# Half exchange and row scales of a convolution block: from TensorE to DMA

### What is the reference?

```
def _ssm_kernel(A_re, A_im, C_re, C_im, log_dt, L):
    dt = exp(log_dt);  dtA = dt[:, None] * (A_re + 1j * A_im)
    K = (C_re + 1j * C_im) * (exp(dtA) - 1.0) / (A_re + 1j * A_im)
    vand = exp(dtA[:, :, None] * arange(L))
    return 2.0 * einsum('chn,hnl->chl', K, vand).real

# x: (2, 128, 256, 256) f32; 64 modes; k1, k2 (128, 512): one per image axis, forward and backward
u = group_norm(x, 32 groups, eps=1e-5)
y = irfft(rfft(u) * (fft(k1) outer rfft(k2)))[:256, :256]   # a separable long convolution of each channel
out = x + y + D * u
```

### What does the change do?

For parts 1 to 7 the exchange of partition halves is done by two DMAs of 64 partitions from `osc` into `g_b`, and VectorE multiplies from there (`k` = 1 first, then `k` = 0 in place). The norms `l1` are stored to DRAM and read back to all 128 partitions into `l1_both` in place of the matmul; `y_scales` stands one turn later. Part 0 stays with TensorE.

```diff
 SECOND = {... 
-          "mod": (2, 3, 3), "prod": (4, 5, 5), "swap": 6, "a": (5, 6), "b": (7, 7), "sum": (8, 8),
-          "mode": 10, "rows": 11, "high": 12, "low": 12, "y": 13, "ybc": 14}
+          "mod": (2, 3, 3), "prod": (4, 5, 5), "a": (5, 6), "b": (7, 7), "sum": (8, 8),
+          "mode": 10, "rows": 11, "high": 12, "low": 12, "ybc": 15}
 LATER = {...
-         "mod": (8, 9, 9), "prod": (10, 11, 12), "swap": 13, "a": (13, 14), "b": (15, 16), "sum": (18, 19),
-         "mode": 21, "rows": 22, "high": 23, "low": 24, "y": 25, "ybc": 26}
+         "mod": (8, 9, 9), "prod": (10, 11, 12), "a": (13, 14), "b": (15, 16), "sum": (18, 19),
+         "mode": 21, "rows": 22, "high": 23, "low": 24, "ybc": 27}
+    l1_dram = nc.dram_tensor("l1_rows", [PARTS, P], F32, kind="Internal")
+        l1_both = sb("l1_both", [P, 2 * PART])
+        def l1_count(c):
+            return 3 * c + 1 if c else 0
...
 @block.sync
+            def exchange(c):
+                sp.wait_ge(g_tab, 3 * c + 1)
+                sp.wait_ge(g_sum, 2 * (c - 1))
+                for to, of in ((slice(0, N), slice(N, P)), (slice(N, P), slice(0, N))):
+                    sp.dma_start(g_b[to, c % 2, 0:HIGH * 2 * PART], osc[of, c % 2, 0:HIGH * 2 * PART]
+                                 ).then_inc(g_moved, 16)
+            def store_scales(c):
+                sp.wait_ge(g_l1, l1_count(c) + 2)
+                sp.dma_start(l1_dram.ap()[c], l1[:, 0]).then_inc(g_l1out, 16)
+            def spread_scales(c):
+                sp.wait_ge(g_l1out, 16 * c)
+                sp.wait_ge(g_ybc, 2 * c)
+                sp.dma_start(l1_both[:, :], bass.AP(l1_dram, c * P, [[0, P], [32, STRIPS], [1, PART // 2]])
+                             ).then_inc(g_l1back, 16)
...
-                if U == 6:
-                    store_rows(1)
-                if U % 8 == 6 and U > 6 and U // 8 + 1 < PARTS:
+                if U == 3:
+                    exchange(1)
+                if U % 8 == 0 and U and U // 8 + 1 < PARTS:
+                    exchange(U // 8 + 1)
+                if U % 8 == 6 and U // 8 + 1 < PARTS:
                     store_rows(U // 8 + 1)
+                    store_scales(U // 8 + 1)
                 if U % 2 == 0 and U and U // 2 + 1 < G:
                     sp.wait_ge(s2_done, 4 * U)
                     if U % 8 == 6:
                         sp.wait_ge(g_vout, out_count(U // 8 + 2))
                     load_w(U // 2 + 1)
+                if U % 8 == 6 and U // 8 + 1 < PARTS:
+                    spread_scales(U // 8 + 1)
...
 @block.gpsimd
             def part_sum(c, k):
-                pool.wait_ge(g_gb, 2 * c + k + 1)
+                pool.wait_ge(g_gb, 2 * c + 2 - k)
...
                     for k in counted(at["sum"], r):
-                        part_sum(c, k)
+                        part_sum(c, 1 - k)
...
 @block.tensor
-            def exchange(c):
-                pe.wait_ge(g_tab, 3 * c + 1)
-                pe.wait_ge(g_ybc, 2 * c)
-                pe.matmul(gen_ps[:, 0:HIGH * 2 * PART], swap[:, :], flat(osc, c, 0), start=True, stop=True
+            def exchange_first():
+                pe.wait_ge(g_tab, 1)
+                pe.matmul(gen_ps[:, 0:HIGH * 2 * PART], swap[:, :], flat(osc, 0, 0), start=True, stop=True
                           ).then_inc(g_swap, 1)
...
             def mode_sums(c):
+                if c:
+                    pe.wait_ge(g_row, c)
+                if c == 1:
+                    pe.wait_ge(g_ybc, 2)
...
-            def y_factor(c):
-                pe.wait_ge(g_l1, 4 * c + 4)
+            def y_factor_first():
+                pe.wait_ge(g_l1, 4)
...
-                    if r == at["swap"]:
-                        exchange(c)
                     if r == at["mode"]:
                         mode_sums(c)
-                    if r == at["y"]:
-                        y_factor(c)
...
 @block.vector
             def part_b(c, k):
-                dve.wait_ge(g_swap, c + 1)
-                dve.tensor_tensor(g_of(g_b, c)[:, k], swapped, factor(c, 1, k), ALU.mult).then_inc(g_gb, 1)
+                dve.wait_ge(g_moved, 32 * c)
+                if k == 0:
+                    dve.wait_ge(g_gb, 2 * c + 1)
+                dve.tensor_tensor(g_of(g_b, c)[:, k], g_of(g_b, c)[:, 0], factor(c, 1, k), ALU.mult
+                                  ).then_inc(g_gb, 1)
...
             def rows_out(c):
+                if c > 1:
+                    dve.wait_ge(g_l1out, 16 * (c - 1))
...
             def rows_low(c):
+                if c:
+                    return
                 dve.tensor_scalar(l1_diag[:, :].rearrange("p (q r) -> p q r", q=STRIPS), ...
...
             def y_scales(c):
-                both_axes = gen_ps[:, 0:2 * PART].rearrange("p (a e h) -> p a e h", a=2, e=2)
+                scales, by = (l1_both, 1) if c else (gen_ps, P)
+                both_axes = scales[:, 0:2 * PART].rearrange("p (a e h) -> p a e h", a=2, e=2)
-                dve.wait_ge(g_yps, c + 1)
+                if c:
+                    dve.wait_ge(g_l1back, 16 * c)
+                else:
+                    dve.wait_ge(g_yps, 1)
...
                 for k in counted(at["b"], r):
-                        part_b(c, k)
+                        part_b(c, 1 - k)
```

More of the change, by code:

```diff
@@ L187, in conv_block @@
         g_swap = sem("exchanged_in_psum")
+        g_moved = sem("exchanged_in_g_b")
         g_ga = sem("g_a_ready")
@@ L193, in conv_block @@
         g_l1 = sem("row_scale_chain")
+        g_l1out = sem("row_scales_stored")
+        g_l1back = sem("row_scales_broadcast")
         g_vhi = sem("v_hi_ready")
@@ L814, in _ @@
             ins.then_inc(s_first, 1)
-            exchange(0)
+            exchange_first()
             pe.wait_ge(s_kdup, 2)
@@ L824, in _ @@
             ins.then_inc(s_kturn, 1)
-            y_factor(0)
+            y_factor_first()
             pe.wait_ge(s_turned, 2)
@@ L898, in fractions, with part_b_first @@
                                          ALU.subtract, ALU.subtract).then_inc(g_frac, 1)
+            def part_b_first(k):
+                dve.wait_ge(g_swap, 1)
+                dve.tensor_tensor(g_of(g_b, 0)[:, k], swapped, factor(0, 1, k), ALU.mult).then_inc(g_gb, 1)
             def part_b(c, k):
-                dve.wait_ge(g_swap, c + 1)
-                dve.tensor_tensor(g_of(g_b, c)[:, k], swapped, factor(c, 1, k), ALU.mult).then_inc(g_gb, 1)
+                dve.wait_ge(g_moved, 32 * c)
[3 more added lines that the diff above has]
+                                  ).then_inc(g_gb, 1)
             def rows_out(c):
@@ L914, in rows_high @@
             def rows_high(c):
-                dve.wait_ge(g_l1, 4 * c + 1)
-                dve.wait_ge(g_yps, c)
+                dve.wait_ge(g_l1, l1_count(c) + 1)
                 dve.tensor_scalar(l1[:, :], l1[:, :], TINY, 1.0 / T_SCALE, ALU.max, ALU.mult).then_inc(g_l1, 1)
-                dve.wait_ge(g_l1, 4 * c + 2)
+                dve.wait_ge(g_l1, l1_count(c) + 2)
                 dve.reciprocal(rl1[:, :], l1[:, :]).then_inc(g_l1, 1)
-                dve.wait_ge(g_l1, 4 * c + 3)
+                dve.wait_ge(g_l1, l1_count(c) + 3)
                 dve.wait_ge(g_vout, out_count(c))
@@ L939, in y_scales @@
             def y_scales(c):
-                both_axes = gen_ps[:, 0:2 * PART].rearrange("p (a e h) -> p a e h", a=2, e=2)
+                scales, by = (l1_both, 1) if c else (gen_ps, P)
+                both_axes = scales[:, 0:2 * PART].rearrange("p (a e h) -> p a e h", a=2, e=2)
                 half = y_half[:, :].rearrange("p (e h) -> p e h", e=2)
-                dve.wait_ge(g_yps, c + 1)
-                dve.tensor_scalar(half, both_axes[:, 0], Y_SCALE * (P * T_SCALE) ** 2, None, ALU.mult
+                if c:
+                    dve.wait_ge(g_l1back, 16 * c)
+                else:
+                    dve.wait_ge(g_yps, 1)
+                dve.tensor_scalar(half, both_axes[:, 0], Y_SCALE * (by * T_SCALE) ** 2, None, ALU.mult
                                   ).then_inc(g_ybc, 1)
@@ L1111, in _ @@
             dve.wait_ge(s_firsted, 1)
-            part_b(0, 0)
-            part_b(0, 1)
+            part_b_first(0)
+            part_b_first(1)
             for k in range(2):
```

### What does the profiler show before the change?

The page is one execution under the profiler, slowest core; times in us unless marked ns, Lnnn a source line. Parts: engine busy times, 40 slices in busy tenths (PEclk is TensorE's granted clock), DMA queues, the critical chain, the costliest instruction groups (busy, mean ns, idle before and its releaser), DMA issues.

```text
span 747.1 us, 17570 instructions
## 1 busy us (share of the span) xinstructions
PE 712.7 (95%) x6806; PEld 626.6 (84%) x6806; DVE 590.8 (79%) x1041; ACT 531.3 (71%) x669; POOL 630.1 (84%) x778
## 2 busy tenths in 40 slices
PE   1499989999999999999999999999999999999997
PEld 1388878888888888888888888888888888888886
DVE  8887978778977799777987789777997777875544
ACT  6889667766787677766887667876777667666651
POOL 1288999989989899899989899898989987877770
PEclk9999999999999999999999999999999999999999
DMA  8465686976878866878668767778768788645442
GB/s 312 163 174 208 188 245 215 295 238 223 259 245 268 251 213 220 274 235 277 232 229 266 234 220 243 267 249 270 212 216 271 238 266 250 231 146 170 139 144 115
DMA packets 134786, 170.14 MB, mean 228 GB/s; under 512 B 2992, under 2 KB 68784, under 8 KB 134704
## 3 DMA queue, kind: packets, MB, share of 16 engines
q1 hardware_dynamic: 134704, 169.03, 70.1%
HBM read 101.39 MB, written 67.63 MB: 226 GB/s over the span
## 4 chain that ended last, share of the span: by engine, by line
PE 87%; POOL 6%; ACT 2%; issue 2%; DMA 1%; DVE 1%; SPq 0%; POOLq 0%; ACTq 0%
PE z_ps L726 42%; PE y_ps L744 42%; POOL xl L433 2%; POOL t_sb L443 2%; DMA x_sb<-in_x 1%; PE gen_ps L772 1%; POOL ang L390 1%; PE y_ps L751 1%; ACT u_sb L524 1%; PE gen_ps L760 1%; PE st_ps L706 0%; POOL r L409 0%; ACT zh L609 0%; ACT u_sb L519 0%; POOL osc L390 0%
## 5 line engine op out<-in xcount | busy, mean ns | idle before, releaser
L726 PE MATMUL z_ps<-W,xh 128*128 128x256 f16 x2048 | 346.5, 274 | 2.5 <-POOL xl L433 2.5
L744 PE MATMUL y_ps<-W,zh 128*128 128x256 f16 x2048 | 345.6, 273 | 1.2 <-DVE t_sb L885 1.1
L433 POOL TENSOR_TENSOR xl<-u_sb,xh 128x1024 f16<-128x1024 f32 x128 | 274.5, 2144 | 42.6 <-ACT xh L601 37.7
L726 PE MATMUL z_ps<-W,xl 128*128 128x256 f16 x1024 | 279.5, 273 | 0.0
L744 PE MATMUL y_ps<-W,zl 128*128 128x256 f16 x1024 | 277.5, 271 | 0.0
L872 DVE SCALAR_TENSOR_TENSOR zl<-z_ps,zh 128x512 f16<-128x512 f32 x256 | 164.6, 685 | 139.4 <-ACT zh L609 139.4
L609 ACT ACTIVATE zh<-z_ps 128x1024 f16<-128x1024 f32 x128 | 130.8, 1022 | 137.0 <-PE z_ps L726 134.9
L726 PEld LDWEIGHTS z_ps<-W,xh 128*128 128x128 f16 x2048 | 199.5, 99 | 29.1 <-POOL xl L433 2.8
L744 PEld LDWEIGHTS y_ps<-W,zh 128*128 128x128 f16 x2048 | 196.3, 97 | 30.1 <-DVE zl L872 1.6
L443 POOL TENSOR_SCALAR t_sb<-x_sb,t_coef 128x512 f32<-128x512 f32 x256 | 203.0, 804 | 0.0
L885 DVE SCALAR_TENSOR_TENSOR t_sb<-y_ps,y_bc,t_sb 128x512 f32<-128x512 f32 x256 | 180.1, 742 | 3.5 <-PE y_ps L744 3.0
(11 more groups left out here) (136 smaller groups left out, 339.8 us busy)
## 6 DMA issues: line engine op xcount, KB each, us to landing
x_sb<-in_x SPq DMA_DIRECT2D x64, 1024.0 KB, 6.4
out<-t_sb SPq DMA_DIRECT2D x63, 1024.0 KB, 5.6
W<-v_rows SPq DMA_DIRECT2D x31, 1032.0 KB, 8.4
W<-v_rows SPq DMA_DIRECT2D x8, 129.0 KB, 3.3
out<-t_sb SPq DMA_DIRECT2D x2, 512.0 KB, 2.7
v_rows<-v SPq DMA_DIRECT2D x32, 16.0 KB
c_in<-in_coefs SPq DMA_DIRECT2D x1, 256.0 KB, 2.7
a_in<-in_params SPq DMA_DIRECT2D x1, 129.0 KB, 2.2
```

What stands on the lines that cost most here:

```text
L433: pool.tensor_tensor(xl[:, n % 4], u_sb[:, n % 4], xh[:, n % 4], ALU.subtract).then_inc(xl_done, 1)
L726: ins = pe.matmul(z_ps[:, n % 2, i, L * t:L * t + L], u[:, n % 4, 2 * i + s, t, :], W[:, g % 2, row + half, s:s + L], start=n_mm == 0, sto ...
L744: ins = pe.matmul(y_ps[:, i, L * s:L * s + L], z[:, n % 2, 2 * i + t, s, :], W[:, w, row + half, t:t + L], start=n_mm == 0, stop=n_mm == 5)
```

### How long did it take before?

| | |
|---|---|
| median of 3 runs | 747.89 us (746.87 to 748.82) |
| profiled execution: its own time | 749.14 us |
| profiled execution: span of the trace | 747.1 us |
| granted TensorE clock, mean | 0.997 |
| busy: TensorE, weight loads | 95%, 84% |
| busy: VectorE, ScalarE, GpSimd | 79%, 71%, 84% |
| DMA, main queue, share of 16 engines | 70.1% |

### What was predicted before the run?

The prediction took TensorE to bound the kernel where the change acts (chain 87% PE): 747.9 us, less 4.0 for work taken off TensorE, plus 0.2 given back, made 744.1 us, range 742.7 to 747.2.

### Did it help?

New time over old: 1.0385, so slower.

The changed kernel takes 775.53 us (median of 4 runs, 774.03 to 780.54) against 747.38 us for the kernel before (median of 4 runs, three of them those of the table above): a ratio of 1.0385, 95% interval 1.0334 to 1.0436. The profiled execution took 776.51 us, its span is 774.5 us (747.1 before), and the mean granted TensorE clock is 0.988 (0.997 before).

A forecast was written before the change was run, and what follows sets the result against it.

The forecast's parts named there:

- Work taken off TensorE comes off the end, one for one: Between two products, parts 1 to 7: exchange 0.43 us and y factor 0.14 us leave TensorE per part, 4.0 us saved.
- The exchange by DMA is hidden: Sync queue: parts 2 to 7 issued some 22 us before VectorE reads, transfers landing in 5.6 to 8.4; part 1 with room.
- The scales take 13 to 15 us to be stored, to pass behind `W` and to land: Sync queue: near 17 us available, about 4 us for the store and 8.4 for `W`; a few us of room.
- The named rival: Late scales behind `W`: VectorE's wait delays z_lo, TensorE idles about 1 us in each of seven parts, 750.9 us; slower 0.10.

### Why was the prediction wrong?

The prediction said 744.1 us, from 742.7 to 747.2; the kernel took 775.5 us.

Main cause: the store of the row scales to DRAM, 128 pieces of 4 bytes from 128 partitions, sits just ahead of a load of `W` in the same queue and holds it up. It takes about 8 us; meanwhile, at part 5, the DMA engines carry 12 to 21 GB/s, where before they carried 304 some 2 us after `W`'s issue. `W` lands 11.6 to 13.5 us after its issue, where the same seven loads landed in 5.6 to 7.2 us before, and TensorE waits for it once in each of seven parts, 23.9 us in all. In four of these the clock was lowered after the wait, for another 7.4 us. With the store left out and the rest of the change in place the kernel took 743.44 us; with only the 32 needed scales stored, by four stores of 8 pieces, it took 743.20 us, where the whole change took 775.53; with the store kept and the read-back left out it took 787.59 us.

Point by point:

- Work taken off TensorE comes off the end, one for one: 0.43 us for the exchange and 0.14 for the y factor in each of seven parts, 4.0 us. Right within the noise, once the store is out of the way: by the ratios 3.6 us (interval 2.2 to 4.9) with four short stores and 3.4 us (2.2 to 4.6) without the store, by the medians 3.0 and 2.7. The change did give this, and lost some 32 us elsewhere.
- The exchange by DMA is hidden. Right for parts 2 to 7. Part 1's, with little room, was awaited by VectorE for 3.2 us, and TensorE's waits for results grew from 1.1 to 2.8 us. With the exchange alone moved to DMA the kernel gained 2.3 us (1.5 to 3.1) of the 3.0 that seven exchanges cost on TensorE.
- The scales take 13 to 15 us to be stored, to pass behind `W` and to land, tight but with room. This is the step that failed. It priced the store like the stores of the rows, by the 4 us from those to the load of `W` (3.0 to 4.0 in the trace), although they move runs of 2 KB and this one single 4-byte elements: the store took 7.8 to 9.0 us, and the scales 15 to 17 in all. For `W` it took the median of all its loads, 8.4 us, where these seven took 5.6 to 7.2 before. And it asked only whether the scales would be late for VectorE. The question was what they stand in front of. The load of `W` comes right behind them, and had little room: in the seven parts it landed 5.5 to 7.9 us later than before, and 2.6 to 4.2 us of that became waits of TensorE.
- It would be slower if the scales came so late that VectorE's wait held up z_lo. Scales did come late, and VectorE waited 20.3 us for them in seven parts, but off the path: at part 2 its wait ended at 231.22 us and the next z_lo had to wait for ScalarE until 234.47. The named rival was the wrong wait in the right transfer.
- That TensorE may lose clock after a wait had no place in the sum. It made the seven waits dearer by about a third.

The Trainium skill's page "DMA: Bandwidth & Descriptors" says, in its rules for kernel authors, that a pattern without a contiguous last dimension becomes one descriptor per element; under "Two DMAs through the same engine are not ordered" it says that descriptors within one queue of an engine start in order and are pipelined. The trace agrees with the first: the kernel without the read-back has 4,224 packets under 512 bytes and the one with the exchange alone 3,216, which is 144 more for each of seven stores: its 128 pieces and 16 besides. It agrees with the second too: at part 5 the store's packets started by 486.9 us and those of `W` from 488 us, before the store had landed at 493.18. Having started, `W` trickles at 12 to 21 GB/s until about 495 us. Read together before the sum, the two could have pointed to the load behind the store.

What stays open is why a store of 4-byte pieces holds the queue so long. It isn't the starting of its packets, which was over within 0.6 us at part 5. At part 2 one store took 7.8 us with 128 pieces, 7.0 us with 64 and 5.5 us with 32, and four stores of 8 pieces together at most 2.25 us. The store from another engine's queue wasn't tried.

### What carries over to other kernels?

For every new transfer ask what stands behind it in its queue, and how much room that one has, before asking whether its own data come in time. Don't price a DMA by its bytes, but look for one with pieces of the same form: half a kilobyte in pieces of 4 bytes cost 8 us here, and the 64 KB of a half exchange, in runs of a kilobyte, landed in about 5. When a small store is the trouble, first store less: taking only the 32 needed pieces, in four stores, turned a loss of 28 us into a gain of 3 to 4. A single store of 32 pieces took 747.43 us in one run, beside 746.03 before: the count alone doesn't tell.

### What did the hardware show beyond that?

Small VectorE operations took longer in the kernel with four short stores, where all operands lie in SBUF, than in the kernel before, where one lies in PSUM. The groups by line of the kernel with four short stores (busy us, mean ns), and then of the kernel before:

```profile
L944 DVE TENSOR_TENSOR g_b<-g_b,turned 128x256 f32<-128x256 f32 x14 | 14.3, 1022 | 2.6 <-DMA g_b<-osc 2.5
L994 DVE TENSOR_SCALAR y_half<-l_both 128x16 f32<-128x16 f32 x7 | 9.8, 1406 | 0.0
```

```profile
L902 DVE TENSOR_TENSOR g_b<-gen_ps,turned 128x256 f32<-128x256 f32 x16 | 6.1, 389 | 1.2 <-ACT turned L647 1.2
L943 DVE TENSOR_SCALAR y_half<-gen_ps 128x16 f32<-128x16 f32 x8 | 1.2, 151 | 0.0
```

The scaling of 16 columns rose from 151 to 1,406 ns and the products from 389 to 1,022 ns. For the scaling the timelines show what it waited out. At part 2 it runs beside a GpSimd operation, first in the kernel with four short stores (its input in SBUF), then in the kernel before (its input in PSUM):

```profile
219.75 2.14 POOL L468 TENSOR_TENSOR xl<-u_sb,xh 128x1024 f16<-128x1024 f32 x1
220.56 1.36 DVE L994 TENSOR_SCALAR y_half<-l_both 128x16 f32<-128x16 f32 x1
```

```profile
217.81 2.14 POOL L433 TENSOR_TENSOR xl<-u_sb,xh 128x1024 f16<-128x1024 f32 x1 [0.65 <-ACT xh L601]
218.09 0.16 DVE L943 TENSOR_SCALAR y_half<-gen_ps 128x16 f32<-128x16 f32 x1
```

With its input in SBUF the scaling ends 0.03 us after the GpSimd operation, and so, to 0.04 us, in all seven parts; with its input in PSUM it is done in 0.16 us in the midst of it. In the changed kernel, at parts 1 and 7, GpSimd ran nothing beside it, and it took 0.17 us from SBUF. So it is not the place of the input alone: in SBUF, the scaling ends when GpSimd's operation does. The pattern has an exception (at part 6 of the changed kernel the scaling took 0.17 us beside a GpSimd operation that had begun 0.06 us before), no run took GpSimd's work away, and for the products it isn't shown. VectorE isn't the bound, and the kernel was still faster.
